# The first expert's first two tiles started ahead of the counts in a fused transformer and mixture-of-experts kernel

## What was changed

The tiles 0 and 1 of the first expert are taken out of the loops and stand as straight code ahead of the wait for `counted`, on SyncE, TensorE, ScalarE and VectorE. VectorE looks at the fill of the first region after batch 13 has been placed: if it holds at least 512 rows, SyncE waits for 14 scattered batches, otherwise for 16, and then loads tile 0. `firsts[0]` becomes 2, the first expert always has 3 tiles at least, and three more tiles of `xs_d` and two more of `ys_d` are zeroed in phase A. Tile 0 is turned into another PSUM bank. TensorE gets 14 matmuls whose result isn't used, ahead of the last `ranks`.

```diff
-TILES = 2 * B * S // SLOTS + XP - 1 + LEAST
+EARLY = 2
+TILES = 2 * B * S // SLOTS + XP - 1 + LEAST + EARLY
# SyncE, phase_a at i = 2
-                    for n in range(LEAST):
-                        at = (XP - 1) * CAP + n * SLOTS
+                    for at in [(XP - 1) * CAP + n * SLOTS for n in range(LEAST)] + [n * SLOTS for n in range(EARLY + 1)]:
                         sp.dma_start(xs_d[at:at + SLOTS, :]...
# SyncE, after phase A
+            sp.wait_ge(early_set.sem, early_set.per)
+            lo = sp.value_load(early[0:1, 0:1], min_val=1, max_val=B)
+            hi = sp.value_load(early[0:1, 1:2], min_val=1, max_val=B + 1)
+            with sp.Fori(lo, hi) as g:
+                sp.wait_ge(scattered, g * (16 * 2 * TH))
+                first_tile(0)
+            sp.wait_ge(ext_made, 1)
+            first_tile(1)
             sp.wait_ge(counted, 1)
...
-            tiles(0, lo, hi)
+            tiles(0, lo, hi, EARLY)
# GpSimd, phase_a at i = B - 2
-                    for t in range(TILES - XP - LEAST + 1, TILES):
+                    for t in range(2 * B * S // SLOTS, TILES):
# TensorE
+            def keep_busy(n, b):
+                for _ in range(n):
+                    mm(bank(b, 0), W0[:, 0, 0:P], W0[:, 0, 0:S], start=True, stop=True)
...
                     if h == 5 and i.has(-3):
+                        if i.is_(B + 2):
+                            pe.wait_ge(A.s_max, B * H)
+                            keep_busy(14, S_BANK)
                         pe.wait_ge(pick_done, i.n - 2)
                         ranks(i.at(-3))
...
-            pe.wait_ge(counted, 1)
-            pe.wait_ge(rank_read, B)
...
-            turn(0)
+            pe.wait_ge(A.pv_read, 2 * B)
+            turn(0, TURN0_BANK)
+            pe.wait_ge(A.s_max, B * H)
+            pe.wait_ge(A.exp_done, B * H)
+            pe.wait_ge(x2_read, 2 * B)
+            pe.wait_ge(rank_read, B)
+            for g in range(EARLY):
+                tile(g, 0, 64)
+            pe.wait_ge(counted, 1)
# ScalarE
-            act.wait_ge(counted, 1)
-            act.wait_ge(ys_zeroed, 16 * (XP + LEAST - 1))
+            act.wait_ge(ys_zeroed, 16 * (TILES - 2 * B * S // SLOTS))
...
-            next_turned(0)
+            next_turned(0, TURN0_BANK)
+            for g in range(EARLY):
+                hidden(g, 0)
+                results_out(g)
+            act.wait_ge(counted, 1)
# VectorE
+            def early_tiles():
+                early_set.begin(dve, 0)
+                early_set.then(v.tensor_copy(firsts[:, 0:1], c("desc", XP - EARLY, XP - EARLY + 1, rows=1)))
+                early_set.then(v.tensor_scalar(early_f[:, 0:1], filled[0:1, 0:1], float(EARLY * SLOTS), -2.0, ALU.is_ge,
+                                               ALU.mult))
+                early_set.then(v.tensor_scalar(early_f[:, 1:2], early_f[:, 0:1], float(B + 1), None, ALU.add))
+                early_set.then(v.tensor_scalar(early_f[:, 0:1], early_f[:, 0:1], float(B), None, ALU.add))
+                early_set.then(v.tensor_copy(early[:, :], early_f[:, :]))
+                early_set.end()
...
                     if h == 6 and i.has(-3):
                         place(i.at(-3))
+                        if i.is_(B):
+                            early_tiles()
...
+            for g in range(EARLY):
+                dve.wait_ge(ew_in[0], 64)
+                dve.wait_ge(ey_made, g + 1)
+                if g:
+                    dve.wait_ge(ey_out, g * 16)
+                v.tensor_tensor(ey[:, :, :], two(6), eb3[:, 0, :].unsqueeze(1).to_broadcast([P, TH, E]),
+                                ALU.add).then_inc(ey_read, 1)
...
-        "least": np.tile(np.array([1] * (XP - 1) + [LEAST], f), (P, 1)),
+        "least": np.tile(np.array([EARLY + 1] + [1] * (XP - 2) + [LEAST], f), (P, 1)),
```

More of the change, by code:

```diff
@@ L252, in build @@
         firsts = sb("firsts", [1, XP + LEAST], I32)
+        early_f = sb("early_f", [1, 2])
+        early = sb("early", [1, 2], I32)
         ew = [sb(f"ew{p}", [P, KB * M + MB * M + MB * E]) for p in range(2)]
@@ L359, in build @@
         counted = sem("counted")
+        early_set = Chain(sem("early_set"), 5)
         end0_out = sem("end0_out")
@@ L408, in build @@
         ALL = XP + LEAST - 1
+        TURN0_BANK = 5
         TURN_BANK, Q_BANK, ROWS_BANK = 7, 2, 3
@@ L535, in _, with first_tile @@
             steps(sp, phase_a, 0, 2, 3)
+            def first_tile(t):
+                sp.dma_start(ex[:, :, :], xs_d[t * SLOTS:t * SLOTS + SLOTS, :].rearrange("(a p) e -> p a e", p=P))\
+                  .then_inc(ex_in, 16)
+            sp.wait_ge(early_set.sem, early_set.per)
[6 more added lines that the diff above has]
+            first_tile(1)
             sp.wait_ge(counted, 1)
@@ L545, in bounds, with tiles @@
                         sp.value_load(firsts[0:1, bass.ds(after, 1)], min_val=0, max_val=TILES))
-            def tiles(e, lo, hi):
+            def tiles(e, lo, hi, gone=0):
                 with sp.Fori(lo, hi) as g:
                     sp.wait_ge(ext_made, g)
-                    t = nc.s_assert_within(g - lo, 0, CAP // SLOTS - 1)
-                    sp.dma_start(ex[:, :, :], xs_d[bass.ds(e * CAP + t * SLOTS, SLOTS), :]
+                    t = nc.s_assert_within(g - lo, 0, CAP // SLOTS - 1 - gone)
+                    sp.dma_start(ex[:, :, :], xs_d[bass.ds(e * CAP + (t * SLOTS + gone * SLOTS), SLOTS), :]
                                  .rearrange("(a p) e -> p a e", p=P)).then_inc(ex_in, 16)
@@ L690, in scatter @@
                     else:
-                        pool.wait_ge(xs_zeroed, 16 * LEAST)
+                        pool.wait_ge(xs_zeroed, 16 * (LEAST + EARLY + 1))
                     pool.wait_ge(pos_done, r.n + 1)
@@ L1070, in _, with turn @@
             steps(pe, phase_a, 0, 2, 3)
-            pe.wait_ge(counted, 1)
-            pe.wait_ge(rank_read, B)
-            def turn(g):
+            def turn(g, b=7):
                 pe.wait_ge(ex_in, g * 16 + 16)
@@ L1080, in turn @@
                         lo = k * S + th * P
-                        last = nc.tensor.transpose(ps[:, 7, lo:lo + P], ex[:, th, k * P:k * P + P], c("ident"))
+                        last = nc.tensor.transpose(ps[:, b, lo:lo + P], ex[:, th, k * P:k * P + P], c("ident"))
                 last.then_inc(ext_made, 1)
@@ L1092, in tile @@
                 pe.wait_ge(ext_read, g + 1)
-                pe.wait_ge(h1_read, g * 4)
+                if not (isinstance(g, int) and g == 0):
+                    pe.wait_ge(h1_read, g * 4)
                 for m in range(MB):
@@ L1105, in tile @@
                     pe.wait_ge(nt_done, 2)
-                pe.wait_ge(h2_read, g * 4)
+                if not (isinstance(g, int) and g == 0):
+                    pe.wait_ge(h2_read, g * 4)
                 for k in range(MB):
@@ L1117, in tile @@
                     turn_rows(xn, TURN_BANK, tr3_made)
-                pe.wait_ge(ey_read, g)
+                if not (isinstance(g, int) and g == 0):
+                    pe.wait_ge(ey_read, g)
                 for th in range(TH):
@@ L1384, in _, with next_turned @@
             steps(act, phase_a, 0, 2, 3)
-            act.wait_ge(counted, 1)
-            act.wait_ge(ys_zeroed, 16 * (XP + LEAST - 1))
-            def next_turned(g):
+            act.wait_ge(ys_zeroed, 16 * (TILES - 2 * B * S // SLOTS))
+            def next_turned(g, b=7):
                 act.wait_ge(ext_made, g + 1)
-                go(exT[:, :, :].rearrange("p k s -> p (k s)"), bank(7), ACT.Copy).then_inc(ext_read, 1)
+                go(exT[:, :, :].rearrange("p k s -> p (k s)"), bank(b), ACT.Copy).then_inc(ext_read, 1)
             def modulate(dst, b, which, r):
@@ L1412, in hidden @@
                         act.wait_ge(h1_made, g * 2 + m // 2 + 1)
-                    if m == 0:
+                    if m == 0 and not (isinstance(g, int) and g == 0):
                         act.wait_ge(h2_made, g * 4)
@@ L1803, in _ @@
             sums = t816[:, :, :].rearrange("p a b -> p (a b)")[:, 0:XP * (XP + LEAST)].rearrange("p (s e) -> p s e", e=XP)
-            counts.then(v.tensor_copy(endrow[:, :], filled[0:1, :]))
+            counts.then(v.tensor_scalar(endrow[:, :], filled[0:1, :], float(EARLY * SLOTS), None, ALU.max))
             counts.then(v.scalar_tensor_tensor(ntf[:, :], filled[:, :], float(SLOTS - 1), c("base"), ALU.add,
@@ L1814, in _ @@
             counts.then(v.tensor_tensor(first_f[:, :], first_f[:, :], c("more"), ALU.add))
-            v.tensor_copy(firsts[:, :], first_f[0:1, :]).then_inc(counted, 1)
+            v.tensor_copy(firsts[:, 1:], first_f[0:1, 1:]).then_inc(counted, 1)
             dve.wait_ge(counted, 1)
```

## The program it belongs to

```python
# B, S, E = 16, 256, 256; 8 experts, M = 512, top 2 of 8
x = x + L0(x, cond)      # attention with 16 heads, gated, plus a field term
x = x + L1(x, cond)      # a linear map of each row
x = x + L2(x, cond)      # the experts:
    xn = rms_w * (x * rsqrt(mean(x * x) + EPS))
    gate_w = softmax(xn @ wg_W + wg_b + (genre_embed @ gg_W + gg_b))
    topk_w, topk_i = top_k(gate_w, 2)
    h1 = relu(x @ W1[e] + b1[e]); h2 = relu(h1 @ W2[e] + b2[e])
    out_e = h2 @ W3[e] + b3[e]           # weighted by gate_w, only the two chosen
x = x + L3(x, cond)      # attention and a gated MLP
```

## Where the time went without the edit

| | |
|---|---|
| time, median of 3 runs (lowest to highest) | 1790.55 us (1789.92 to 1791.66) |
| the profiled execution's own time | 1790.33 us |
| its span | 1788.8 us |
| TensorE (PE) busy | 1629.7 us, 91% |
| VectorE (DVE) busy | 844.0 us, 47% |
| ScalarE (ACT) busy | 798.5 us, 45% |
| GpSimd (POOL) busy | 506.8 us, 28% |
| mean granted clock of TensorE | 0.966 |

### Profiler output for the unedited kernel

One profiled execution on the slowest core, in us unless ns is written; L12 is line 12 of the kernel. 1 busy time (PEld: TensorE's weight loads), 2 busy tenths in 40 slices (PEclk: granted clock), 3 DMA queues, 4 the chain that ended last, 5 costly groups with the idle time before them and its releaser, 6 DMA issues.

```text
span 1788.8 us, 31034 instructions
## 1 busy us (share of the span) xinstructions
PE 1629.7 (91%) x9842; PEld 1262.4 (71%) x9843; DVE 844.0 (47%) x1935; ACT 798.5 (45%) x1577; POOL 506.8 (28%) x829
## 2 busy tenths in 40 slices
PE   5789999999749999999999986899989999999998
PEld 4556666666428888888888864677767777777766
DVE  5578878888640000000000334556555555665543
ACT  3456666676512222222222325555545555555431
POOL 1235555555530000000000314444324333332000
PEclk7899999999969999999999998999999999999999
DMA  6565555565442122121222253333323333332100
GB/s 164 166 165 145 134 134 145 129 149 145 168 147 67 54 85 85 35 85 41 85 91 78 76 133 94 75 89 81 87 71 85 80 89 80 87 92 64 34 10 14
DMA packets 132651, 171.55 MB, mean 96 GB/s; under 512 B 15360, under 2 KB 108576, under 8 KB 131760
## 3 DMA queue, kind: packets, MB, share of 16 engines
q1 hardware_dynamic: 109728, 118.92, 26.1%
q0 software_dynamic: 12736, 41.43, 6.9%
q10 hardware_dynamic: 10064, 9.70, 1.6%
HBM read 108.37 MB, written 57.43 MB: 93 GB/s over the span
## 4 chain that ended last, share of the span: by engine, by line
PE 69%; DVE 6%; issue 6%; DMA 6%; ACT 3%; POOL 2%; SPq 2%; ACTq 0%; DVEq 0%; POOLq 0%
PE ps L1110 14%; PE ps L1162 12%; PE ps L1123 7%; PE ps L1242 6%; PE ps L1096 6%; PE ps L799 5%; PE ps L921 4%; PE ps L897 3%; PE ps L907 3%; PE ps L936 2%; PE ps L1222 2%; DMA xt<-in_xT 1%; PE ps L956 1%; DMA oT<-oT 1%; SPq L472 1%
## 5 line engine op out<-in xcount | busy, mean ns | idle before, releaser
L1646 DVE TENSOR_REDUCE mx<-ps 128x2 f32<-128x512 f32 x512 | 350.3, 690 | 153.6 <-PE ps L897 127.0
L1325 ACT ACTIVATE pr<-ps 128x512 f32<-128x512 f32 x512 | 298.2, 598 | 138.1 <-PE ps L907 120.6
L1162 PE MATMUL ps<-xnT,ew 128*128 128x256 f32 x1024 | 249.2, 388 | 23.2 <-issue 14.2
L1110 PE MATMUL ps<-hid,ew 128*128 128x256 f32 x1152 | 255.5, 380 | 2.0 <-ACT hid L1415 1.9
L1841 DVE TENSOR_TENSOR ey<-ps,eb 128x512 f32<-128x512 f32 x36 | 24.9, 692 | 472.6 <-PE ps L1123 472.6
L897 PE MATMUL ps<-Kst,Qst 96*128 96x256 bf16 x1024 | 203.3, 282 | 39.9 <-DMA Qst<-qk_parts 23.7
L1110 PEld LDWEIGHTS ps<-hid,ew 128*128 128x128 f32 x1152 | 216.0, 190 | 31.9 <-ACT hid L1415 3.9
L1162 PEld LDWEIGHTS ps<-xnT,ew 128*128 128x128 f32 x1024 | 186.8, 192 | 62.2 <-issue 25.0
L907 PE MATMUL ps<-Qst,Kst 120*128 120x256 bf16 x1024 | 199.4, 277 | 16.5 <-ACT pr L1325 14.9
L897 PEld LDWEIGHTS ps<-Kst,Qst 96*128 96x128 bf16 x1024 | 88.9, 100 | 126.6 <-DVE mx L1646 38.2
L1415 ACT ACTIVATE hid<-ps,c 128x256 f32<-128x256 f32 x144 | 59.5, 472 | 204.7 <-PE ps L1096 198.6
(11 more groups left out here) (262 smaller groups left out, 2203.6 us busy)
## 6 DMA issues: line engine op xcount, KB each, us to landing
qk_parts<-parts SPq DMA_DIRECT2D x64, 384.0 KB, 2.9
Kst<-qk_parts SPq DMA_DIRECT2D x64, 192.0 KB
Qst<-qk_parts SPq DMA_DIRECT2D x64, 192.0 KB
ex<-expert_in SPq DMA_DIRECT2D x37, 256.0 KB, 2.7
expert_out<-ey ACTq DMA_DIRECT2D x36, 256.0 KB, 2.1
Kst<-qk_parts SPq DMA_DIRECT2D x64, 128.0 KB
Qst<-qk_parts SPq DMA_DIRECT2D x64, 128.0 KB
ew<-in_W POOLq DMA_DIRECT2D x16, 512.0 KB, 6.1
```

The costliest lines, as they stand in the source:

```text
L1110: last = mm(bank(2 + m, 0), w2[:, k, m * P:m * P + P], hid[:, 0, k, :], start=k == 0, stop=k == MB - 1)
L1162: last = mm(bank(b, u), Wgu[:, k, lo:lo + P], n2T[:, k, :], start=k == 0, stop=k == KB - 1)
L1325: go(pr[:, h % 8, :, :].rearrange("p a s -> p (a s)"), bank(T_BANK + h % 2), ACT.Exp, scale=SCALE).then_inc(a.exp_done, 1)
L1646: v.reduce_max(mx[:, :, h], two(S_BANK + h % 2), axis=AX).then_inc(a.s_max, 1)
```

## Timing with the edit

Run time stayed within half a per cent, up by 0.24%.

| | before | changed |
|---|---|---|
| time, median of 18 runs each (lowest to highest) | 1789.68 us (1784.58 to 1793.12) | 1794.39 us (1790.54 to 1798.30) |
| ratio to before (95% interval) | | 1.0024 (1.0015 to 1.0034) |
| span of the profiled execution | 1788.8 us | 1789.0 us |
| PE busy | 1629.7 us | 1633.0 us |
| DVE busy | 844.0 us | 845.0 us |

The kernel became slower, by 4.7 us in the medians. The profiled execution of the changed kernel was the fastest of its 18 (1790.54 us), so the spans tie; the stretches of the two traces tell where time went, their total doesn't.

What follows compares the result with a forecast made beforehand. The prediction took TensorE to set the end at the seam between the phases, so tile 0's gain should reach the end. It summed 12.4 + 1.5 - 0.4, or 13.5 us, to 1777.0 us, between 1773.5 and 1784.0 us.

Steps and rivals of the forecast that it cites:

- That the early load would go early: Seam between the phases: tile 0 issued near 509 us, first product at 515.1 to 515.6 instead of 527.79, 12.2 to 12.7 us.
- What a false condition brings: Under 512 rows, tile 0's load waits for all 16 batches, nothing gained; with larger zero stores delaying phase A, 1795 us.
- That the zero stores cost 0 to 1 us: Phase A: the added zero stores were put at a cost of 0 to 1 us.
- The clock: Tile 0: unused matmuls fill most of the gap before the last ranks, so about 1.5 us more gained.
- no tile was added: First expert: the reload of the weights at 574.55 comes after three tiles, the new minimum, so no tile is added.
- the five VectorE operations: VectorE: the five added operations fall where it waited for TensorE.
- The size put on the seam: Seam between the phases: second TensorE gap of 12.70 us removed, 12.4 us in the sum, plus 1.5 us from the clock.
- the predicted 12.4 + 1.5 us: Seam: 12.4 us from tile 0's earlier first product, and 1.5 us from the clock.

Runs made afterwards that it cites:

- both edits: Changed kernel asking for 256 rows instead of 512, tile 1's load behind all scatters, without the three added zero stores: 1785.72 us, ratio 0.9964.

## Review

### Why the prediction was wrong

The kernel became slower, 1794.39 us instead of 1789.68, because the load meant to go early went out when it did before, while three zero stores added for it were still paid for in phase A. Step by step:

- **That the early load would go early.** The prediction put tile 0's load near 509 us and the first product 12 to 13 us sooner. It named the condition, 512 rows of the first expert after 14 of 16 batches, as what could undo it, but took 513 to 768 rows in all as making it likely. This is the step that failed. The condition was false: the expert gets 591 rows, 442 of them in 14 batches. The load went out 15.36 us after the last batch's rows were stored, and TensorE waited 11.75 us for it instead of 12.70. With nothing altered but the comparison (256 rows instead of 512) and a wait for all scatters ahead of tile 1's load, it went out 2.15 us after the store. The chance was read from the tile count alone: three tiles say that the total lies between 513 and 768, and 14/16 of that is 449 to 672, on both sides of the threshold. The routing depends on the batch and the last two batches brought 149 of the 591 rows (25%, not 12.5%). That count needs the inputs or the reference, not the profile.
- **What a false condition brings.** The prediction said that then nothing is gained, and named this together with delays by the larger zero stores as the strongest way to a slower kernel, at 1795 us. It gave a slower kernel a chance of 0.04, and its range ended at 1784.0 us. That way is the one the kernel went: 1794.39 us. The path was seen and its chance misjudged; that the time fits so closely is partly luck, as the stores were put at 0 to 1 us elsewhere in the prediction.
- **That the zero stores cost 0 to 1 us.** Mis-sized. The main cause of the slower time is these stores, with next to nothing earned at the seam to pay for them: 1.6 us by the traces, from the last ranks to the second tile's first product. With the three stores of 256 KB alone added to the kernel before, the stretch between the row stores of batches 0 and 1 grew from 27.62 to 30.35 us (31.14 us in the changed kernel), as the copy of attention output behind them took 5.39 us instead of 2.60, and the time rose by 2.7 us (interval -0.2 to 5.7). Taken out of the changed kernel they gave back 3.9 us (ratio to before 1.0002 instead of 1.0024), and taken out of the one with the lower threshold 4.8 us (0.9964 instead of 0.9991). All three agree in sign and roughly in size. The first by itself is within its uncertainty; the last is the clearest, as both kernels ran on one chip side by side (intervals 0.9978 to 1.0005 with the stores, 0.9948 to 0.9979 without). They stood in a stretch that the prediction didn't read: the trace of before showed there that TensorE waits 0.54 us for a copy on the same queue.
- **The clock.** The prediction expected 1.5 us from tile 0 running at the full clock. The unused matmuls did fill the gap (6.84 us, 0.44 us left), and the granted clock was at 1.00 at 515 to 520 us, where before it was at 0.50 from 510 us on; but the 11.75 us wait let it fall to 0.50 again, and tile 0 took 16.26 us from product to product instead of 16.53. Where the load was early, with 256 rows asked for, the first product took 3.69 us instead of 5.63, but the clock fell in the wait for tile 1 behind it, and the next product took 8.93 us instead of 7.07. So in none of the runs did the clock bring the 1.5 us. The Trainium skill, "TensorE: Matmul & The Clock Gate", section "What's actually happening", says that throttled is the default state and activity releases it; the trace agrees, 1.00 behind the unused matmuls and 0.50 after the idle stretch.
- **Right:** no tile was added, and the five VectorE operations didn't delay the last ranks (6.57 us after the last store of rows, before and changed). What the seam gains reaches the end, as far as the runs show: with the load early and the stores gone the kernel took 1785.72 us, ratio 0.9964 (0.9948 to 0.9979). The size put on the seam is also plausible: with 256 rows asked for, 25.15 us passed from the last ranks to the second tile's first product, instead of 31.84 before. Without the wait for tile 1 (6.73 us) and the slow product behind it (1.86 us) it would be 16.6 us. That is an estimate of 15 us gained, next to the predicted 12.4 + 1.5 us; no run shows it, as none had both tiles early.
- **What stays open:** how much of the 4.7 us is the stores. Between the traces the later batches of phase A differ by up to 5.5 us (362.0 us before, 364.1 with the stores alone, 363.8 changed, 367.5 changed without the stores, 364.7 with the lower threshold, 365.9 with the threshold and without the stores, from batch 1's store to the last), in no order that the edits explain. The kernel before has the shortest of the six, so of the 5.07 us by which the ranks came later the stores explain about 3 us, between batches 0 and 1; the rest is not explained. Behind the last tile the traces differ again, by up to 5 us: from its second product to the end 747.2 us before, 743.7 changed, 742.3 with the stores alone. One trace each doesn't tell chance from cause. More stores in a row, which would enlarge the effect, were not tried, and no run left the unused matmuls out, so their own worth is not measured.

### What to carry to other kernels

A branch on data is worth what the data makes of it: count the value that it compares, with the real inputs, before its gain is put into a sum, and read in the trace which way it went by when the load behind it is issued. Preparation that a fast path needs is paid on the slow path too, so stores that zero a buffer belong where no transfer on the critical chain stands behind them on the same queue (no run moved them there). Keeping TensorE busy ahead of a wait keeps its clock only until the next long wait: here 6.7 us undid it.

### What was not expected of the hardware

Three zero stores of 256 KB, issued in 2.3 us more of SyncE's time (4.45 instead of 2.18 us), made small copies of 16 KB that were issued some 11 us later land 2.8 us later (5.37 and 5.39 us in the chain, 2.60 without them). By then the stores themselves had drained: they moved some 340 GB/s until about 130 us, against 128 us with four stores. But the loads behind them went out 2.05 us later (128.43 instead of 126.38), and these and the transfers behind them still filled the DMA engines when the copies were issued, at 134.88. The busy share at 132 to 136 us was 0.99 with the three stores in the changed kernel and 1.04 with them alone, 0.73 before and 0.71 with both edits. What fits is that the delay is handed on along the queue: in the changed kernel 4480 of the 4483 packets from 120 to 145 us are on that one. Windows of the changed kernel, then of the one with both edits:
```profile
129.00:130.00 1.00, 1.00 (x8) 0.80 (x6) 0.97 (x3) 0.75 (x2) 0.92 (x2) 1.00 0.96 347
132.00:136.00 4.00, 2.80 (x32) 1.12 (x31) 3.44 (x8) 3.95 (x7) 2.99 (x4) 1.00 0.99 195
```
```profile
129.00:130.00 1.00, 1.00 (x10) 0.80 (x8) 0.96 (x3) 0.75 (x2) 0.92 (x2) 1.00 0.33 78
132.00:136.00 4.00, 2.86 (x32) 1.17 (x31) 3.45 (x8) 3.95 (x7) 2.98 (x4) 1.00 0.71 174
```
One wait undoes the clock: in the kernel with both edits a wait of 6.71 us for tile 1 was enough that the products behind it took 8.84 us, where they take 7.07 us at the full clock. The granted clock in it and behind it:
```profile
525.00:530.00 5.00, 1.94 (x7) 1.77 (x8) 1.29 (x6) 0.60 (x1) 1.84 (x3) 0.57 0.90 290
530.00:535.00 5.00, 5.00 (x19) 4.18 (x18) 0.00 (x0) 0.00 (x0) 1.74 (x3) 0.75 0.62 215
```
